# The low part of v: from VectorE's subtraction to a matmul by minus one and a ScalarE drain

## The chip, the cores and the metric

The kernel runs on one core of one Trainium2 chip. The metric is the device time of one execution in microseconds (us), the median of three runs. The engines are named as in the profile: PE is TensorE (PEld its weight loads), DVE is VectorE, ACT is ScalarE, POOL is GpSimd, SP is SyncE, which only issues DMAs here.

## What is computed

The reference is a time mix in the RWKV style followed by a mixture of experts, on 2 sequences of 4096 tokens with 256 channels. The change lies in the time mix. Cut to what matters:

```python
xx = shifted(x) - x                       # the token before, minus this one
m  = tanh((x + xx*maa_x) @ maa_w1)        # "hid"
mw, mk, mv, mr = m @ maa_w2               # four mixes
xw, xk, xv, xr = (x + xx*(maa_n + mn) for n in "wkvr")
r, k, v = xr @ W_r, xk @ W_k, xv @ W_v
w = decay + tanh(xw @ decay_w1) @ decay_w2
# per head of 16 channels, token by token:
kv = outer(k_t, v_t)
y_t = r_t @ (S + u * kv);   S = exp(-exp(w_t)) * S + kv
y = layernorm(y) @ W_o;     x = layernorm(x + y)
# then 32 experts, two for each token, and a last layernorm
```

Here v is needed twice: as it is (`v_full`, for the u term), and spread so that each of the 16 value channels of a head meets all 16 key channels. The kernel spreads v with a matmul by a 0/1 matrix (`pick_v`) in the fp32r format. That format keeps fewer digits than fp32, so v is split: a high part, which is v rounded to fp32r, and a low part, which is v minus the high part, rounded to fp32r in its turn. The two lie above one another in `v_stack`, and one matmul adds them up again.

## The kernel before

The 8192 tokens are worked in 16 chunks of 512. The time mix runs in rounds, written out without a loop in the program. Round i has 16 steps p. In step p, DVE multiplies two spread rows of v by k (L877) and scans them along the 512 tokens (L884). Beside the scans of chunk i, round i carries stage A of chunk i+1 (all that makes w, k, v and r) and stage C of chunk i-1 (layernorm, W_o, the residual, the second layernorm, the gate, and the places of the tokens among the experts). Every step has two slots, 2p and 2p+1. The table `AT` (L333) says in which slot a piece of stage A is issued, and `C_AT` (L347) the same for stage C. Each engine runs through the same slots in its own program, in order, and semaphores tie the engines together. A prologue (`chunks`, L441) runs stage A of chunk 0 alone. Round 0 has no stage C, rounds 1 to 14 have both, and round 15 has no stage A.

The pieces of stage A share two banks of PSUM in turn (`pa_of`, L362): the pieces in the order of `AT` take bank 0, bank 1, bank 0 and so on. PE may fill a bank only when the piece before it in that bank was drained (`a_fill`, L478, and `wait_drained`, L369). V0 and V1 are the two halves of v (slots 15 and 16), mr0 and mr1 the halves of the r mix (slots 18 and 19). V0 and mr0 share a bank, V1 and mr1 the other.

V as it is before the change: PE multiplies xv by W_v into the bank (L531). ACT, in the same slot, copies the bank to `v_parts[:, 0]` as fp32r (the high part, L1059, semaphore `v_high`) and to `v_full` as fp32 (L1060, `v_kept`). Three slots later (`LATER["V"]`, L338, so slots 18 and 19, both in step 9) DVE subtracts the high part from the bank into `v_parts[:, 1]` (L789), which frees the bank. SP waits for both halves and issues four DMAs from `v_parts` to `v_stack` (`stack_v`, L384). PE needs `v_stack` first in step 15 of the round, for the next chunk (`spread_v`, L601).

What PE issues in steps 6 to 12 of a round, in this order (the helper names are those of the tensor block):

- step 6: the spread for step 7, K0 (L531, wk_sb), a sum over a group of scans (`reduce_y`, L612 and L619), K1; step 7: the spread for step 8 (L609), a turn of the normed y back (L563), V0 (L531, wv_sb), another turn.
- step 8: the spread for step 9, V1, `reduce_y`, then W_o on half of the tokens (wo0, L571).
- step 9: the spread for step 10, mr0 (L515), mr1 (L515), wo1 (L571).
- step 10: the spread for step 11, e0 (L537), `reduce_y` with its end (L625), e1 (L537).
- step 11: the spread for step 12, R0 (L531, wr_sb); step 12: the spread for step 13, R1, `reduce_y`, which starts a new sum in `ypsum` and so waits until ACT has kept the last one (`keep_y`, L1149).

On ACT the drains of mr0 and mr1 (L1044) stand in slots 18 and 19, the second layernorm's root (L1109) in slot 22, the drain of R0 (L1072) and the second layernorm itself (L1120) in slot 23, and `keep_y` at the start of step 12. On DVE the residual adds (z0, z1, L817) stand in slots 18 and 20, the inverse of the second root (L804) in slot 23. On POOL, the mixes (L1261, L1263) stand one slot behind the drains of ACT or DVE; the product of four scans with r (`multiply`, L1277) stands in every second step, and `multiply` of a round's last group comes behind the scans of step 15. Behind that stands the scatter of finished rows (`stage_c` of POOL, L1281, L1310).

DVE's piece that the change removes:

```python
dve.wait_ge(v_high, ...); dve.wait_ge(v_kept, ...)
dve.tensor_tensor(v_parts[:, 1, h, :], pa_of(f"V{h}"), v_parts[:, 0, h, :].bitcast(F32),
                  ALU.subtract).then_inc(drained_sem(f"V{h}"), 1)
```

Of the kernel before, what the change touches and what calls it, by code (L numbers as in the profile page):

```python
# [16 lines left out]
F32 = mybir.dt.float32  # L17
BF16 = mybir.dt.bfloat16
F32R = mybir.dt.float32r
U32 = mybir.dt.uint32  # L20
ALU = mybir.AluOpType
ACT = mybir.ActivationFunctionType
AX = mybir.AxisListType

P = 128
# [6 lines left out]
def stage_value(index, per_stage, within):  # L32

    return index * per_stage + within
# [59 lines left out]
def time_mix(nc, x_rows, sums, xe_dram, maa_x, maa_w, maa_k, maa_v, maa_r, maa_w1, maa_w2, decay,  # L94
# [7 lines left out]
    NH = C // P  # L102
# [21 lines left out]
    with ExitStack() as ctx:  # L124
        def sb(name, shape, dt=F32):
            return ctx.enter_context(nc.sbuf_tensor(name, shape, dt))
# [4 lines left out]
        def sem(name):  # L131
            return ctx.enter_context(nc.semaphore(name))
# [20 lines left out]
        gate_sb = sb("gate_sb", [P, NH, E])  # L153
        gate_bias = sb("gate_bias", [P, E])
        pick_v = sb("pick_v", [P, JG, P], F32R)
        sum_y = sb("sum_y", [P, QUAD, 32])
        sum_head = sb("sum_head", [P, HS, HPH])
        sum_own = sb("sum_own", [P, NH, P])
# [65 lines left out]
        hid_split = sem("hid_split")  # L224
        hid_set = sem("hid_set")
        v_kept = sem("v_kept")
        weighed = sem("weighed")
        seen_set = sem("seen_set")
        fresh_set = sem("fresh_set")
# [105 lines left out]
              "B0": 27, "B1": 28}  # L335
        FA = {name: k for k, name in enumerate(AT)}

        LATER = {"hid": 3, "V": 3, "B": 3}  # L338
        NA = len(FA)
        NAB = NA // 2  # L340
        assert NA % 2 == 0
# [20 lines left out]
        def pa_of(name):  # L362

            return pa[:, FA[name] % 2, :]

        def drained_sem(name):
            return a_drained[FA[name] % 2]
# [88 lines left out]
        def _(pe):  # L456
# [25 lines left out]
            def stage_a(i, par, s):  # L482
                if s == AT["x0"]:
                    pe.wait_ge(x_loaded, stage_value(i, 16, 16))
                for h in range(NH):
                    if s == AT[f"x{h}"]:
                        a_fill(i, f"x{h}")
                        for q in range(TPC):
                            last = pe.transpose(pa_of(f"x{h}")[:, q * P:(q + 1) * P], x_tok[:, q, h * P:(h + 1) * P],
                                                ident[:])  # L490
                        last.then_inc(a_full, 1)
                if isinstance(i, int) and i == 0:
                    first_constants(s)
                if s == AT["hid"]:
                    a_fill(i, "hid")
                    wait_drained(pe, i, "x1")
                    wait_drained(pe, i, "x0")
                    pe.wait_ge(x_moved, stage_value(i, 1, 1))
                    for h in range(NH):
                        pe.matmul(pa_of("hid"), w1_sb[:, h, :], xT[:, h, 1:TC + 1], start=h == 0, stop=False)  # L500
                    for h in range(NH):
                        last = pe.matmul(pa_of("hid"), w1_before[:, h, :], xT[:, h, 0:TC], start=False,
                                         stop=h == NH - 1)
                    last.then_inc(a_full, 1)
                for f, n in enumerate(MIXES):
                    for h in range(NH):
                        if s == AT[f"m{n}{h}"]:
                            a_fill(i, f"m{n}{h}")

                            for k, (wp, hp) in enumerate(((0, 0), (1, 0), (0, 1))):  # L510
                                if f == 0 and h == 0 and k == 0:
                                    pe.wait_ge(hid_split, stage_value(i, 1, 1))
                                if f == 0 and h == 0 and k == 2:
                                    wait_drained(pe, i, "hid")
                                last = pe.matmul(pa_of(f"m{n}{h}"), w2_sb[:, wp, f, h * P:(h + 1) * P],  # L515
                                                 hid_parts[:, hp, :], start=k == 0, stop=k == 2)
                            last.then_inc(a_full, 1)
                if s == AT["dw"]:
                    a_fill(i, "dw")
                    pe.wait_ge(mixed, stage_value(i, MIX * NH, NH))  # L520
                    for h in range(NH):
                        last = pe.matmul(pa_of("dw")[0:DDEC, :], dw1_sb[:, h, :], xm[:, XM_OF["w"], h, :],
                                         start=h == 0, stop=h == NH - 1)
                    last.then_inc(a_full, 1)
                for n, w_sb, order in (("K", wk_sb, 1), ("V", wv_sb, 2), ("R", wr_sb, 3)):
                    for h in range(NH):
                        if s == AT[f"{n}{h}"]:
                            a_fill(i, f"{n}{h}")
                            pe.wait_ge(mixed, stage_value(i, MIX * NH, (order + 1) * NH))
                            for g in range(NH):  # L530
                                last = pe.matmul(pa_of(f"{n}{h}"), w_sb[:, g, h * P:(h + 1) * P],  # L531
                                                 xm[:, XM_OF[n.lower()], g, :], start=g == 0, stop=g == NH - 1)
                            last.then_inc(a_full, 1)
                for h in range(NH):
                    if s == AT[f"e{h}"]:
                        a_fill(i, f"e{h}")
                        pe.matmul(pa_of(f"e{h}"), dw2_sb[:, h * P:(h + 1) * P], hid_w[:], start=True, stop=True  # L537
                                  ).then_inc(a_full, 1)
                    if s == AT[f"B{h}"]:
                        a_fill(i, f"B{h}")  # L540
                        pe.wait_ge(rk_done, stage_value(i, NH, h + 1))
                        pe.matmul(pa_of(f"B{h}"), sum_own[:, h, :], xx[:, h, :],
                                  start=True, stop=True).then_inc(a_full, 1)
# [162 lines left out]
        def _(dve):  # L706
# [28 lines left out]

            dve.wait_ge(pool_const, PICK_AT)
            nc.vector.tensor_copy(pick_v[:], pick_raw).then_inc(pick_set, 1)
            def late_constants():
                dve.wait_ge(s_const, N_CONST)
                dve.wait_ge(s_w, 16 * len(loads))  # L740
                for g in range(NH):
                    last = nc.vector.tensor_copy(
                        wv_sb[:, g, :].rearrange("p (a j h) -> p a j h", a=NH, j=HS),
                        xm[:, 0, g, 0:C].rearrange("p (a h j) -> p a j h", a=NH, j=HS))
                last.then_inc(wv_ordered, 1)
                for h in range(NH):
                    nc.vector.tensor_scalar(sum_own[:, h, :], sum_head[:].rearrange("p j h -> p (j h)"),
                                            u_col[:, h:h + 1], None, ALU.mult).then_inc(own_set, 1)
                dve.wait_ge(pick_set, 1)
                dve.wait_ge(wv_ordered, 1)  # L750
                dve.wait_ge(wo_ordered, NH)
                for half, bank in enumerate((vb[:, 0, 0, :], pc)):
                    nc.vector.tensor_copy(wo_sb[:, half, :], bank[:, 0:C]).then_inc(wo_kept, 1)
                    nc.vector.tensor_copy(g_col[:, half:half + 1], bank[:, C:C + 1]).then_inc(wo_kept, 1)
                    nc.vector.tensor_copy(b_col[:, half:half + 1], bank[:, C + 1:C + 2]).then_inc(wo_kept, 1)
                dve.wait_ge(wo_kept, 3 * NH)

            def stage_a(i, par, s):
# [22 lines left out]
                if s == AT["hid"] + LATER["hid"]:  # L781
                    dve.wait_ge(hid_split, stage_value(i, 1, 1))
                    dve.tensor_tensor(hid_parts[:, 1, :], pa_of("hid"), hid_parts[:, 0, :].bitcast(F32), ALU.subtract  # L783
                                      ).then_inc(drained_sem("hid"), 1)
                for h in range(NH):
                    if s == AT[f"V{h}"] + LATER["V"]:
                        dve.wait_ge(v_high, stage_value(i, NH, h + 1))
                        dve.wait_ge(v_kept, stage_value(i, NH, h + 1))
                        dve.tensor_tensor(v_parts[:, 1, h, :], pa_of(f"V{h}"), v_parts[:, 0, h, :].bitcast(F32),  # L789
                                          ALU.subtract).then_inc(drained_sem(f"V{h}"), 1)  # L790
                for h in range(NH):
                    if s == AT[f"B{h}"] + LATER["B"]:
                        dve.wait_ge(a_full, stage_value(i, NA, FA[f"B{h}"] + 1))
# [193 lines left out]
        def _(act):  # L987
# [23 lines left out]
            def stage_a(i, par, s):  # L1011
# [17 lines left out]
                if isinstance(i, int) and i == 0 and s == AT["mv0"]:  # L1029
                    act.wait_ge(s_w, 16 * len(loads))  # L1030
                    act.wait_ge(s_const, N_CONST)
                if s == AT["hid"]:
                    drain(i, "hid")

                    act.activation(pa_of("hid"), pa_of("hid"), ACT.Tanh).then_inc(hid_set, 1)
                    act.wait_ge(hid_set, stage_value(i, 1, 1))
                    act.activation(hid_parts[:, 0, :], pa_of("hid"), ACT.Copy).then_inc(hid_split, 1)
# [797 lines left out]
```

## Time and profile before

| | us |
|---|---|
| median of three runs | 2292.96 |
| the three runs | 2294.53, 2292.96, 2291.90 |
| span of the profiled execution, first to last instruction | 2290.2 |
| the rest of the median, around the span | 2.8 |
| time mix, from the start to the last round's end | some 1240 |
| experts and the last norm | the rest |

The profiled execution has no other time listed than its span; the 2.8 us are the median's distance from it.

The profile's page shows shares of each engine over the whole span. Those mix the time mix, where DVE is the busiest, with the experts, where PE is. For this change a stretch inside the time mix is read, and within it the timeline of one round on each engine: start, duration, engine and line, what is written from what, and in brackets how long the engine sat idle ahead of it and what ended that. "x4" says that four like instructions are merged into one row. Instructions on one engine overlap a little, so the distance between two starts is the price of one in a row, not its duration.

### The profile page before, as it was taken

The numbers are of one execution on the slowest core, as the hardware profiler recorded it, in microseconds if no ns is written. First come the engines' busy times: TensorE is split into PE (matmuls) and PEld (weight loads), VectorE is DVE, ScalarE is ACT, GpSimd is POOL, SyncE is SP. The second block draws the span as 40 slices with busy tenths as digits, with TensorE's granted clock in tenths as the row PEclk, the third lists the DMA queues.
The fourth block names the chain that finished last, engine by engine and source line by source line (L and its number), as shares of the span: only waits on it lengthen the run. The fifth ranks groups of instructions, "written<-read, shape, count | busy, mean of one in ns | idle before, by whom it ended". The sixth has DMA issues, their size and how long they took to land. (4 is left out here: it accounts for less than half of the span.)

```text
span 2290.2 us, 30789 instructions
## 1 busy us (share of the span) xinstructions
PE 1911.8 (83%) x9894; PEld 1324.9 (58%) x9894; DVE 1816.3 (79%) x3065; ACT 1089.8 (48%) x2114; POOL 1377.6 (60%) x947
## 2 busy tenths in 40 slices
PE   6887778778877887788866499999999999999980
PEld 2333433333333433334323399999999999999970
DVE  3999999999999999999996466666666666666645
ACT  2244454445543554445432355555555555555536
POOL 4767778778877787778774144444444444444440
PEclk9999999999999899999976699999999999999995
DMA  8831211121112111211110355454544554555427
GB/s 213 215 72 47 65 29 56 47 65 37 47 46 62 42 48 35 62 51 36 40 53 30 102 124 123 122 122 120 122 122 116 121 121 120 119 123 120 119 51 294
DMA packets 160587, 209.28 MB, mean 91 GB/s; under 512 B 12813, under 2 KB 136113, under 8 KB 160497
## 3 DMA queue, kind: packets, MB, share of 16 engines
q1 hardware_dynamic: 106160, 143.07, 21.3%
q0 software_dynamic: 28672, 34.78, 8.9%
q10 hardware_dynamic: 25664, 30.35, 4.9%
q8 instruction: 41, 0.67, 0.1%
q14 instruction: 50, 0.40, 0.1%
HBM read 118.65 MB, written 75.53 MB: 85 GB/s over the span
## 5 line engine op out<-in xcount | busy, mean ns | idle before, releaser
L884 DVE TENSOR_TENSOR_SCAN S<-wT,S,vb 128x512 f32<-128x512 f32 x512 | 624.6, 1261 | 0.0
L1277 POOL TENSOR_TENSOR prod<-S,rT 128x2048 f32<-128x2048 f32 x128 | 536.5, 4198 | 137.2 <-DVE S L884 136.6
L1517 PE MATMUL up<-x_parts,w_parts 128*128 128x308 f32 x3072 | 464.0, 307 | 1.5 <-DVE x_parts L1630 1.5
L1532 PE MATMUL down<-w_parts,h_parts 128*128 128x512 f32 (+1 forms) x1280 | 452.6, 396 | 0.0
L1517 PEld LDWEIGHTS up<-x_parts,w_parts 128*128 128x128 f32 x3072 | 439.1, 189 | 4.2 <-issue 1.8
L1592 POOL TENSOR_TENSOR ye<-ye,weight 128x256 f32<-128x256 f32 (+1 forms) x160 | 197.9, 1237 | 383.7 <-DVE ye L1686 383.7
L1570 ACT ACTIVATE h_full<-up,b_now 128x616 f32<-128x616 f32 x256 | 198.8, 777 | 420.8 <-PE up L1517 409.3
L1600 POOL DMA_INDIRECT sums<-ye,sum_at x160 | 283.5, 1772 | 147.3 <-POOL ye L1592 136.0
L1673 DVE TENSOR_TENSOR h_parts<-h_full,h_parts 128x616 fp32r<-128x616 f32 x256 | 206.7, 808 | 192.6 <-ACT h_parts L1570 192.3
L1535 PE MATMUL down<-w_parts,h_parts 128*128 128x256 f32 (+1 forms) x1280 | 357.4, 279 | 0.0
L877 DVE TENSOR_TENSOR vb<-vb,kT 128x512 f32<-128x512 f32 x512 | 327.5, 685 | 22.9 <-PE vb L609 22.8
L609 PE MATMUL vb<-v_stack,pick_v 128*128 128x512 f32 x512 | 211.0, 496 | 117.0 <-DVE S L884 117.0
L1532 PEld LDWEIGHTS down<-w_parts,h_parts 128*128 128x128 f32 (+1 forms) x1280 | 235.2, 184 | 65.4 <-DVE h_parts L1673 7.9
L1535 PEld LDWEIGHTS down<-w_parts,h_parts 128*128 128x128 f32 (+1 forms) x1280 | 235.5, 184 | 0.0
L609 PEld LDWEIGHTS vb<-v_stack,pick_v 128*128 128x128 f32 x512 | 90.5, 204 | 209.6 <-DVE S L884 163.3
L619 PE MATMUL ypsum<-prod,sum_y 128*32 128x512 f32 x1024 | 158.5, 695 | 57.0 <-POOL prod L1277 28.9
L1570 ACT ACTIVATE h_parts<-up,b_now 128x616 fp32r<-128x616 f32 x256 | 196.6, 768 | 0.0
L1263 POOL TENSOR_TENSOR xm<-xm,xT 128x512 f32<-128x512 f32 x128 | 138.2, 1089 | 27.1 <-DVE xm L778 22.1
L515 PE MATMUL pa<-hid_parts,maa_w_sb 128*128 128x512 f32 x384 | 132.6, 450 | 24.3 <-DVE hid_parts L783 14.7
L1310 POOL DMA_INDIRECT expert_in_rows<-x_row,put_slot x120 | 118.6, 989 | 48.4 <-issue 34.5
L1683 DVE TENSOR_TENSOR ye<-down,b_sb 128x256 f32<-128x256 f32 (+1 forms) x160 | 68.0, 425 | 92.4 <-PE down L1535 91.0
L515 PEld LDWEIGHTS pa<-hid_parts,maa_w_sb 128*128 128x128 f32 x384 | 69.7, 198 | 80.5 <-issue 23.2
(229 smaller groups left out, 2671.4 us busy)
## 6 DMA issues: line engine op xcount, KB each, us to landing
w_raw<-in_L_ffn_w_dram SPq DMA_DIRECT2D x64, 1024.0 KB, 8.1
expert_in_rows<-y_tok ACTq DMA_DIRECT2D x30, 652.5 KB, 9.3
xe<-expert_in_rows SPq DMA_DIRECT2D x32, 522.0 KB
v_stack<-v_parts SPq DMA_DIRECT2D x64, 256.0 KB, 4.5
x_tok<-in_L_attn_x_dram SPq DMA_DIRECT2D x16, 512.0 KB, 3.8
x_res<-in_L_attn_x_dram SPq DMA_DIRECT2D x16, 512.0 KB, 3.8
rows<-sums SPq DMA_DIRECT2D x16, 512.0 KB, 6.5
out_dram<-rows ACTq DMA_DIRECT2D x16, 512.0 KB, 4.7
```

The costliest lines, as they stand in the source:

```text
L515: last = pe.matmul(pa_of(f"m{n}{h}"), w2_sb[:, wp, f, h * P:(h + 1) * P], hid_parts[:, hp, :], start=k == 0, stop=k == 2)
L609: pe.matmul(vb[:, p % 2, g, :], pick_v[:, j % JG, :], v_stack[:, par, half, j // JG, :], start=True, stop=True).then_inc(vb_full, 1)
L877: dve.tensor_tensor(vb[:, p % 2, g, :], vb[:, p % 2, g, :], kT[:, par, half, :], ALU.mult).then_inc(kv_done, 1)
L884: dve.tensor_tensor_scan(line[:, 1:TC + 1], wT[:, par, half, :], vb[:, p % 2, g, :], line[:, 0:1], ALU.mult, ALU.add).then_inc(scanned, 1)
L1277: pool.tensor_tensor(prod[:, q % 2], S[:, q % RING, :, 0:TC], rT[:, par, half, None, :].to_broadcast([P, QUAD, TC]), ALU.mult).then_inc(pr ...
L1517: last = pe.matmul(up[:, f % 2, half, 0:HC], w1_parts[:, par, wp, k, f * P:(f + 1) * P], x_parts[:, par, xp, k, half * HC:(half + 1) * HC] ...
L1532: pe.matmul(down[0:m, (par * TILES + t) % 2, :, :], h_parts[:, 0, f, t * P:t * P + m], w2_parts[:, par, :, f, :], start=f == 0, stop=False)
L1535: last = pe.matmul(down[0:m, (par * TILES + t) % 2, 0, :], h_parts[:, 1, f, t * P:t * P + m], w2_parts[:, par, 0, f, :], start=False, stop ...
L1570: act.activation(out.rearrange("p (a b) -> p a b", a=2), up[:, f % 2, :, 0:HC], ACT.Gelu, bias=b1_now[:, par, f:f + 1]).then_inc(gelu_done, 1)
L1592: pool.tensor_tensor(ye[0:m, par, t, :], ye[0:m, par, t, :], weight[0:m, par, t:t + 1].to_broadcast([m, C]), ALU.mult).then_inc(y_weighed, 1)
L1600: pool.indirect_dma_start(out=sums[:, :], out_offset=bass.IndirectOffsetOnAxis(ap=sum_at[0:m, par, t:t + 1], axis=0), in_=ye[0:m, par, t, ...
L1673: dve.tensor_tensor(h_parts[:, 1, f, :], h_full[:, f % 2, :], h_parts[:, 0, f, :].bitcast(F32), ALU.subtract).then_inc(h_low, 1)
```

## The change

The low part is now made by PE. `minus_one` is the identity times minus one, as fp32r, made once by DVE from `ident`. Two slots after V (`LATER["V"]` goes from 3 to 2: slots 17 and 18), PE waits for both of ACT's copies and multiplies the high part by `minus_one` onto V's bank, without clearing it, so that the bank holds v minus its high part. ACT, in the same slot, waits for that and copies the bank to `v_parts[:, 1]`, which frees the bank. DVE's subtraction is gone. In PE's program the new matmul stands ahead of the mixes and of stage C of its slot: for V0 between `reduce_y` of step 8 and wo0, for V1 between the spread of step 9 and mr0. In ACT's program the new copy of V1 stands ahead of the drain of mr0.

```diff
+        minus_one = sb("minus_one", [P, P], F32R)
...
+        v_lowered = sem("v_lowered")
+        minus_set = sem("minus_set")
...
-        LATER = {"hid": 3, "V": 3, "B": 3}
+        LATER = {"hid": 3, "V": 2, "B": 3}
...
+                for h in range(NH):
+                    if s == AT[f"V{h}"] + LATER["V"]:
+                        if i == 0 and h == 0:
+                            pe.wait_ge(minus_set, 1)
+                        pe.wait_ge(v_high, stage_value(i, NH, h + 1))
+                        pe.wait_ge(v_kept, stage_value(i, NH, h + 1))
+                        pe.matmul(pa_of(f"V{h}"), minus_one[:], v_parts[:, 0, h, :], start=False, stop=True,
+                                  skip_group_check=True).then_inc(v_lowered, 1)
                 for f, n in enumerate(MIXES):
...
+            nc.vector.tensor_scalar(minus_one[:], ident[:], -1.0, None, ALU.mult).then_inc(minus_set, 1)
...
-                for h in range(NH):
-                    if s == AT[f"V{h}"] + LATER["V"]:
-                        dve.wait_ge(v_high, stage_value(i, NH, h + 1))
-                        dve.wait_ge(v_kept, stage_value(i, NH, h + 1))
-                        dve.tensor_tensor(v_parts[:, 1, h, :], pa_of(f"V{h}"), v_parts[:, 0, h, :].bitcast(F32),
-                                          ALU.subtract).then_inc(drained_sem(f"V{h}"), 1)
...
+                for h in range(NH):
+                    if s == AT[f"V{h}"] + LATER["V"]:
+                        act.wait_ge(v_lowered, stage_value(i, NH, h + 1))
+                        act.activation(v_parts[:, 1, h, :], pa_of(f"V{h}"), ACT.Copy
+                                       ).then_inc(drained_sem(f"V{h}"), 1)
                 if s == AT["hid"]:
                     drain(i, "hid")
```

## Rows read from the trace of the kernel before

**Rows 1.** The page: busy time of each engine, share of the span, instructions.

```profile
PE 1911.8 (83%) x9894; PEld 1324.9 (58%) x9894; DVE 1816.3 (79%) x3065; ACT 1089.8 (48%) x2114; POOL 1377.6 (60%) x947
```

**Rows 2.** Windows: busy PE, PEld, DVE, ACT, POOL; granted clock, DMA share, GB/s.

```profile
270.00:1100.00 830.00, 664.99 (x2722) 316.12 (x2715) 782.09 (x1204) 393.43 (x981) 660.96 (x423) 0.94 0.17 49
598.00:602.00 4.00, 3.54 (x5) 1.03 (x6) 4.00 (x7) 0.00 (x0) 3.85 (x4) 0.58 0.00 0
```

**Rows 3.** Groups by line on DVE: the subtraction.

```profile
L789 DVE TENSOR_TENSOR v_parts<-pa,v_parts 128x512 fp32r<-128x512 f32 x32 | 21.9, 684 | 15.7 <-ACT v_full L1060 15.7
```

**Rows 4.** Timeline of POOL: last product of rounds 1, 3, 4 and 14.

```profile
193.00 4.18 POOL L1277 TENSOR_TENSOR prod<-S,rT 128x2048 f32<-128x2048 f32 x1 [6.74 <-DVE S L884]
...
343.41 4.18 POOL L1277 TENSOR_TENSOR prod<-S,rT 128x2048 f32<-128x2048 f32 x1 [6.74 <-DVE S L884]
...
417.52 4.20 POOL L1277 TENSOR_TENSOR prod<-S,rT 128x2048 f32<-128x2048 f32 x1 [6.74 <-DVE S L884]
...
1168.26 4.21 POOL L1277 TENSOR_TENSOR prod<-S,rT 128x2048 f32<-128x2048 f32 x1 [6.73 <-DVE S L884]
```

**Rows 5.** Timeline of PE in round 4, steps 6 to 12.

```profile
374.00 1.95 PE L531 MATMUL pa<-xm,wk_sb 128*128 128x512 f32 x4 [1.21 <-POOL xm L1263]
...
382.12 0.71 PE L609 MATMUL vb<-v_stack,pick_v 128*128 128x512 f32 x2
382.67 1.88 PE L531 MATMUL pa<-xm,wv_sb 128*128 128x512 f32 x4
...
385.47 1.99 PE L571 MATMUL pc<-wo_sb,yT 128*128 128x256 f32 x8
...
387.76 0.86 PE L515 MATMUL pa<-hid_parts,maa_w_sb 128*128 128x512 f32 x3
388.85 0.96 PE L515 MATMUL pa<-hid_parts,maa_w_sb 128*128 128x512 f32 x3 [0.22 <-DVE v_parts L789]
...
398.61 1.96 PE L531 MATMUL pa<-xm,wr_sb 128*128 128x512 f32 x4 [1.80 <-POOL xm L1263]
...
404.67 1.06 PE L619 MATMUL ypsum<-prod,sum_y 128*32 128x512 f32 x8 [1.92 <-ACT y_sum L1149]
```

**Rows 6.** Timeline of ACT in the same round.

```profile
385.07 0.59 ACT L1060 ACTIVATE v_full<-pa 128x512 f32<-128x512 f32 x1
388.66 0.69 ACT L1044 ACTIVATE xm<-pa,mu 128x512 f32<-128x512 f32 x1 [2.99 <-PE pa L515]
```

**Rows 7.** Timeline of POOL in the same round.

```profile
389.43 1.28 POOL L1261 TENSOR_TENSOR xm<-xm,xx 128x512 f32<-128x512 f32 x1 [2.45 <-ACT xm L1044]
...
397.38 1.09 POOL L1263 TENSOR_TENSOR xm<-xm,xT 128x512 f32<-128x512 f32 x1
```

**Rows 8.** Timeline of DVE in the same round.

```profile
383.15 0.69 DVE L789 TENSOR_TENSOR v_parts<-pa,v_parts 128x512 fp32r<-128x512 f32 x1 [0.38 <-ACT v_full L1060]
...
387.50 0.69 DVE L817 TENSOR_TENSOR x_row<-pc,x_res 128x512 f32<-128x512 f32 x1
...
399.18 0.18 DVE L804 RECIPROCAL rstd<-rstd 128x4 f32<-128x4 f32 x1 [0.75 <-ACT rstd L1109]
...
406.59 1.29 DVE L877 TENSOR_TENSOR vb<-vb,kT 128x512 f32<-128x512 f32 x2 [0.16 <-PE vb L609]
```

**Rows 9.** Timeline of PE in round 7: K0.

```profile
598.46 3.60 PE L531 MATMUL pa<-xm,wk_sb 128*128 128x512 f32 x4 [1.93 <-POOL xm L1263]
```

**Rows 10.** Timelines of PE (mr1) and DVE (step 12) in round 0.

```profile
96.16 1.08 PE L515 MATMUL pa<-hid_parts,maa_w_sb 128*128 128x512 f32 x3 [3.17 <-DVE v_parts L789]
...
105.40 1.30 DVE L877 TENSOR_TENSOR vb<-vb,kT 128x512 f32<-128x512 f32 x2 [2.21 <-PE vb L609]
```

**Rows 11.** Timelines of PE (mr0), ACT and POOL (mr0) in the prologue.

```profile
37.99 0.96 PE L515 MATMUL pa<-hid_parts,maa_w_sb 128*128 128x512 f32 x3 [0.25 <-DVE v_parts L789]
...
38.27 0.59 ACT L1060 ACTIVATE v_full<-pa 128x512 f32<-128x512 f32 x1
...
39.76 1.28 POOL L1261 TENSOR_TENSOR xm<-xm,xx 128x512 f32<-128x512 f32 x1 [5.83 <-ACT xm L1044]
```

## The prediction

> **What bounds the kernel now.** The page comes first: DVE 79% busy, PE 83% [rows 1]. That mixes two stages, so I read the windows of the time mix next: from 270 to 1100 DVE is busy 782.1 of 830.0 us, 94%; PE has 665.0, POOL 661.0, ACT 393.4 [rows 2]. By busy time alone DVE is the bound, and the subtraction is 32 instructions of 0.684 [rows 3].
>
> The timeline of one round on each engine says otherwise. I start from POOL's last product of a round, which waits for DVE's last scan [rows 4], and follow round 4 from 343.41. POOL then works without a gap worth naming (the product, the scatter, two products, four mixes) until PE's K0 at 374.00, which waits for POOL (idle 1.21) [rows 5]. From K0 PE is in a row: sums, V0, V1, turns, wo0 at 385.47, mr0 at 387.76, with mr0 done at 388.62 [rows 5]. ACT drains it 0.04 later, at 388.66 [rows 6]; POOL takes that at 389.43, after 2.45 idle, and ends mr1's mix at 397.38 + 1.09 = 398.47 [rows 7]; PE's R0 starts at 398.61 after 1.80 idle [rows 5]; ACT drains R0, norms and keeps y; PE's sum waits 1.92 for that at 404.67 [rows 5]; the spread behind it on PE reaches DVE, which waited 0.16, at 406.59 [rows 8]. DVE runs steps 14 and 15 and POOL's next last product starts at 417.52 [rows 4]. The loop is closed: 74.11 us, and each link starts within 0.2 us of the one before. DVE stands in it for the last 11 us alone.
>
> Where DVE subtracts (383.15 and 388.1, step 9), it runs ahead of PE. It waited 0.38 before V0's subtraction; its z0 starts at 387.50, when PE's wo0 ends (385.47 + 1.99 = 387.46); and it waits 0.75 at 399.18 for a root behind PE's e1 [rows 5, 8]. So DVE has over 1 us to spare here, and what it saves becomes waiting.
>
> **The change, part by part.** The sum is made on the span, 2290.2; the three runs' median lies 2.8 above it, and I carry the differences over to 2293.0.
>
> *Removed: two subtractions in a round.* In rounds 1 to 14 they are worth nothing, by the loop above: DVE would wait at z0 for wo0. If that cover were gone, they would be worth 2 x 0.684 + 0.38 = 1.75 a round.
>
> *Added on PE: two matmuls, both inside the loop.* V0's stands ahead of wo0, V1's ahead of mr0, so mr0 starts two matmuls later. Nearest row: two spreads of the same shape and format, 382.12, next start 382.67: 0.55, so 0.27 each [rows 5]. Their inputs are there: ACT's copies of V1 end at 385.66 [rows 6]. I take 0.54 for mr0, R0, y and the end of the round. Bounds: the next shape up is a plain fp32 product, two instructions of 1.88 / 4 = 0.47, so 0.94 each and 1.9 a round; below, nothing in the loop shrinks by it, so 0. At mr1 the wait of 0.22 for DVE [rows 5] goes, but mr1's mix is behind POOL's product anyway.
>
> *Added on ACT: two copies of 0.59.* V0's falls into the 2.99 that ACT idles before 388.66 [rows 6]. V1's is the tight one: its matmul starts at 387.76 + 0.27 = 388.03, ends 0.71 - 0.27 = 0.44 later, the copy ends at about 389.1, and mr0 ends on PE at 388.62 + 0.54 = 389.16. Cover 0.05; without it each tenth of lateness at ACT goes straight into the loop.
>
> *Moved: the wait for the bank.* PE now waits for ACT ahead of wo0 and of mr0. Behind that wait stand wo0, the spread for step 10 and mr0; in rounds 1 to 14 ACT is done over 2 us before (V1: 385.66 for 388.03). SP's four DMAs for v start some 0.3 later; they are wanted in step 15, over 20 us on. POOL's queue is not passed. `minus_one` is one short DVE instruction in the prologue, long before V0.
>
> *Prologue.* Here PE has nothing to put between. mr0 started at 37.99, once V0 was subtracted. Now it stands behind V1's matmul, which waits for ACT's copy at 38.27 + 0.59 = 38.86, plus 0.44: about 39.4 with ACT's low copy. POOL's mix at 39.76 follows it [rows 11], then R0 and all of round 0: +1.4 (0 to 2).
>
> *Round 0.* It has no stage C and the old wait is real: PE stood 3.17 for V1's subtraction, and DVE later stood 2.21 for PE's spread [rows 10]. Both go, and the subtractions with them: 2.21 + 2 x 0.684 = 3.6 (1.4 to 3.6).
>
> Sum: prologue +1.4, round 0 -3.6, together -2.2; rounds 1 to 14 take 14 x 0.54 = +7.6 if a longer loop shows as a longer round.
>
> *Does it show?* Rounds are not equal. Every second one, from 3 to 13, six in all, runs K0's or R0's four matmuls at TensorE's lower level, 1.2 GHz. Round 7 is one: K0 in 3.60 where round 4 has 1.95, granted clock 0.58 there, after PE had stood 1.93 instead of 1.21 [rows 2, 5, 9]. Such a round takes 1.7 more. Yet two neighbours always sum to much the same: 193.00 to 343.41 is 150.4, and 13 rounds from 193.00 to 1168.26 take 975.3, 75.02 each [rows 4]. A round of 74.1 is followed by one that the clock stretches; the clock fills rounds up to about 75.0. A loop of 74.1 + 0.54 = 74.65 is still under that. So I take it that the low stretches come less often (some 4 fewer in 14 rounds, 7.6 / 1.7) and the average stays at 75.0: rounds 1 to 14 cost 0, between 0 and 7.6. The Trainium skill (TensorE: Matmul & The Clock Gate, Part 1) says that throttled is the clock's default and activity releases it; by that more work on PE means fewer low stretches, and the sum would be the same -2.2.
>
> Forecast: 2293.0 - 2.2 = 2290.8, say 2291.
>
> **The rivals.**
>
> *The loop grows and the clock gives nothing back (slower).* Place: PE between K0 and mr0; price 0.54 a round, 14 rounds; it decides where low stretches stay as many as now. For it: the links of rows 5 to 8 have no slack. Against it: the constant sum of two rounds. 2293.0 - 2.2 + 7.6 = 2298.4.
>
> *DVE is the bound after all (faster).* Then 2 x 0.684 + 0.38 leaves each of 14 rounds, 24.5, and 2.2 from the ends: 2266. For it: 94% busy. Against it: DVE's 0.75 wait in every round and POOL's 6.74 in front of its last product, which DVE's part of the loop sets, not step 9. The Trainium skill (Perfetto Trace Analysis, Identifying the Most-Contended Engine) says that the engine with the highest occupancy is the one to relieve first; by that this rival is the forecast, 2266. The trace speaks against it here: it has DVE both busiest and waiting.
>
> *The matmul isn't the cheap one, or ACT's copy comes late.* At 0.94 each, 1.9 a round outruns what the clock can take back: 74.1 + 1.9 = 76.0, a full 1.0 over 75.02, 14 rounds, 2293.0 - 2.2 + 13.7 = 2304.5, and more with low stretches on top. The identical format of the spreads speaks against it.
>
> **How the numbers follow.** A measurement here can tell some 0.2%, 4.6 us, from no change. Forecast 0.60: its own range is 2287 to 2295, since where the low stretches fall is worth two of them (3.4); 0.10 of the 0.60 lies below 2288.4. Slower loop 0.28, range 2295 to 2303, two thirds of it above 2297.6. DVE bound 0.08. Dear matmul 0.04. Faster 0.10 + 0.08 = 0.18; slower 0.18 + 0.04 + a little = 0.23; same 0.59. The range takes the forecast's and most of the slower loop: 2286.5 to 2300.
>
> **What would show it.** Right: L789 gone, about 30 matmuls at 0.27 apart in rounds; DVE standing over 1 us at z0 (L817) or the root (L804) in each round, with its busy time down by 21 and its idle time up by as much; mr0 to R0 as now; shortest round 74.6 where it was 74.1; fewer of the four-matmul rows at 3.5 or more; round 0 without the 2.21. The slower loop: as many low stretches as now, mean round 75.5. DVE bound: z0 without a wait, rounds near 73.3. Wrong altogether: mr0 waiting on ACT, or R0 not waiting for POOL.

## The result and the profile after

The changed kernel takes 2304.2 us (median of four runs, 2298.6 to 2309.2) beside 2292.4 for the kernel before on the same chip: a ratio of 1.005, 95% interval 1.0034 to 1.0067. It is 11.8 us slower. The forecast was 2291.0 with a range up to 2300.0, so the result lies outside and on the side of the slower rival, 6 us beyond that rival's 2298.4. The profile shown here is of the fastest of the four runs (2298.6, span 2297.0); the first experiment has a profile of a slower run of the same kernel (2308.5). Three single executions among the experiments below (one repeat, four repeats, fillers 2 and 7 in the changed kernel) took 2583.6 to 8927.8 us at a mean granted clock of 0.20 to 0.73 and are left out of every time here.

The page after, busy time of each engine, then the windows of the same stretch as in [rows 2]:

```profile
PE 1929.5 (84%) x9926; PEld 1338.8 (58%) x9926; DVE 1795.5 (78%) x3034; ACT 1108.0 (48%) x2146; POOL 1377.1 (60%) x947
```

```profile
270.00:1100.00 830.00, 673.79 (x2732) 324.97 (x2733) 765.90 (x1183) 405.85 (x1003) 659.08 (x419) 0.93 0.17 48
```

DVE's busy time fell by 20.8 [rows 1], as meant; PE's rose by 17.7 and ACT's by 18.2. The mean granted clock of the stretch is 0.93 where it was 0.94 [rows 2].

The timeline of PE in round 6 of the changed kernel, K0 to R0, is to be laid beside [rows 5]:

```profile
529.01 1.95 PE L542 MATMUL pa<-xm,wk_sb 128*128 128x512 f32 x4 [0.80 <-POOL xm L1274]
...
540.48 0.50 PE L514 MATMUL pa<-v_parts,minus_one 128*128 128x512 f32 x1
540.82 1.89 PE L582 MATMUL pc<-wo_sb,yT 128*128 128x256 f32 x8
...
543.00 0.39 PE L514 MATMUL pa<-v_parts,minus_one 128*128 128x512 f32 x1
543.23 1.81 PE L526 MATMUL pa<-hid_parts,maa_w_sb 128*128 128x512 f32 x6
...
554.08 1.96 PE L542 MATMUL pa<-xm,wr_sb 128*128 128x512 f32 x4 [2.04 <-POOL xm L1274]
```

L514 is the new matmul. From its start to the next row are 0.34 and 0.23 us. K0 to mr0 was 13.76 (374.00 to 387.76) and is 14.22, so the loop grew by 0.46; most of the other 0.11 came back at wo0, whose distance to the spread behind it fell from 1.64 to 1.54. K0 to R0 was 24.61 and is 25.07: the same 0.46. R0's wait grew from 1.80 to 2.04.

ACT and POOL in the same round, beside [rows 6, 7]:

```profile
543.43 0.60 ACT L1041 ACTIVATE v_parts<-pa 128x512 fp32r<-128x512 f32 x1 [1.82 <-PE pa L514]
544.13 0.69 ACT L1055 ACTIVATE xm<-pa,mu 128x512 f32<-128x512 f32 x1
```

```profile
544.90 1.27 POOL L1272 TENSOR_TENSOR xm<-xm,xx 128x512 f32<-128x512 f32 x1 [2.95 <-ACT xm L1055]
```

The new copy for V1 ends at 544.03, just ahead of mr0's drain at 544.13. That drain starts 0.90 after mr0, as before (387.76 to 388.66), so ACT's copy costs the loop nothing. mr1, merged with mr0 in the row above, does wait for that copy: its first matmul starts at 544.08, some 0.16 late. Before, DVE's subtraction had held it for 0.40 (388.85 instead of 388.45).

DVE's waits in the same round, beside [rows 8]:

```profile
542.75 0.69 DVE L823 TENSOR_TENSOR x_row<-pc,x_res 128x512 f32<-128x512 f32 x1 [1.41 <-PE pc L582]
...
554.42 0.18 DVE L810 RECIPROCAL rstd<-rstd 128x4 f32<-128x4 f32 x1 [1.34 <-ACT rstd L1120]
...
562.07 1.30 DVE L883 TENSOR_TENSOR vb<-vb,kT 128x512 f32<-128x512 f32 x2 [0.41 <-PE vb L620]
```

What DVE saved became waiting: it now stands 1.41 at z0 (no wait shown before), 1.34 at the root (was 0.75) and 0.41 at the spread (was 0.16).

POOL's last products mark the rounds, as in [rows 4]:

```profile
194.73 4.20 POOL L1288 TENSOR_TENSOR prod<-S,rT 128x2048 f32<-128x2048 f32 x1 [6.75 <-DVE S L890]
...
722.56 4.21 POOL L1288 TENSOR_TENSOR prod<-S,rT 128x2048 f32<-128x2048 f32 x1 [6.74 <-DVE S L890]
...
797.48 4.20 POOL L1288 TENSOR_TENSOR prod<-S,rT 128x2048 f32<-128x2048 f32 x1 [6.74 <-DVE S L890]
...
874.12 4.19 POOL L1288 TENSOR_TENSOR prod<-S,rT 128x2048 f32<-128x2048 f32 x1 [6.74 <-DVE S L890]
...
1173.52 4.20 POOL L1288 TENSOR_TENSOR prod<-S,rT 128x2048 f32<-128x2048 f32 x1 [6.74 <-DVE S L890]
```

The same 13 rounds take 978.8 us, 75.29 each, where they took 75.02; the shortest is 74.57 (was 74.08), and they begin 1.7 later than before. Where R0's four matmuls stand in these rounds is seen in the timeline of PE:

```profile
105.38 3.52 PE L542 MATMUL pa<-xm,wr_sb 128*128 128x512 f32 x4 [3.06 <-POOL xm L1274]
...
175.40 2.37 PE L542 MATMUL pa<-xm,wr_sb 128*128 128x512 f32 x4 [2.04 <-POOL xm L1274]
...
401.56 3.24 PE L542 MATMUL pa<-xm,wr_sb 128*128 128x512 f32 x4 [2.04 <-POOL xm L1274]
...
778.58 1.96 PE L542 MATMUL pa<-xm,wr_sb 128*128 128x512 f32 x4 [2.04 <-POOL xm L1274]
...
853.42 3.75 PE L542 MATMUL pa<-xm,wr_sb 128*128 128x512 f32 x4 [2.04 <-POOL xm L1274]
```

Four matmuls at 2.4 GHz take 1.96 (granted clock 1.00 from 778.6 to 780.5), wholly at 1.2 GHz 3.75 (0.50 from 853.4 to 857.2); values between are a change of level on the way. A row of four over 2.2 us is called low below. Ahead of the R0 at 853.42 PE had worked in a row from 835.0 to 851.4 at a granted clock of 1.00; the clock fell within the wait of 2.04.

The round from 722.56 to 797.48 holds the R0 of 1.96 and takes 74.92; the next one holds the 3.75 and takes 76.64. Rounds without a low row take 74.57 to 74.92, and the difference is POOL's: from the last product to the first DMA of the scatter it took 7.85 in the shortest round (949.15 to 957.00) and 8.19 here (722.56 to 730.75), and one small copy there (L1303) shows 1.27 instead of 0.18. Why is not known. In this run R0 was low in seven of the 14 rounds from round 1 on, and K0 in none; before it was R0 in two and K0 in four.

### The profile page after: what moved, and what is told of

Its sections match the earlier page's. It is cut to its first block and busy times, and to the rows that moved or that the text cites. A ratio compares the mean times of both kernels' runs of the same rounds, so it can differ in the third digit from the quotient of the medians.

```text
span 2297.0 us, 30854 instructions
## 1 busy us (share of the span) xinstructions
PE 1929.5 (84%) x9926; PEld 1338.8 (58%) x9926; DVE 1795.5 (78%) x3034; ACT 1108.0 (48%) x2146; POOL 1377.1 (60%) x947
## 5 line engine op out<-in xcount | busy, mean ns | idle before, releaser
L883 DVE TENSOR_TENSOR vb<-vb,kT 128x512 f32<-128x512 f32 x512 | 327.2, 684 | 23.6 <-PE vb L620 23.6
L526 PEld LDWEIGHTS pa<-hid_parts,maa_w_sb 128*128 128x128 f32 x384 | 72.3, 204 | 74.3 <-issue 27.3
```

Of the source, the lines that this page charges most:

```text
L883: dve.tensor_tensor(vb[:, p % 2, g, :], vb[:, p % 2, g, :], kT[:, par, half, :], ALU.mult).then_inc(kv_done, 1)
```

## The experiments

Times are medians of runs on one chip for each group; ratios are to the kernel before in that group (2292.9 to 2295.2).

### The changed kernel again, and the change taken apart

**The changed kernel, unchanged.**

> The changed kernel once more, unchanged, for its spread and a second profile. Theory (PE's two matmuls stand in the loop between K0 and mr0, 0.46 a round, and low clock at R0 adds to single rounds): shortest round 74.6 again, time between 2297 and 2310, and the profile's rounds over 75 are those with R0's four matmuls over 2.0. Rival (a cost that is the same in each run, of ACT's copies or the waits): all runs within 3 us of each other.

Measured 2306.5, ratio 1.0054 (1.0041 to 1.0067). The timelines of PE and POOL (last products of rounds 1 and 14) of this run:

```profile
527.80 3.60 PE L542 MATMUL pa<-xm,wk_sb 128*128 128x512 f32 x4 [1.94 <-POOL xm L1274]
...
554.51 3.01 PE L542 MATMUL pa<-xm,wr_sb 128*128 128x512 f32 x4 [2.03 <-POOL xm L1274]
...
630.38 3.64 PE L542 MATMUL pa<-xm,wr_sb 128*128 128x512 f32 x4 [2.00 <-POOL xm L1274]
...
706.96 1.95 PE L542 MATMUL pa<-xm,wr_sb 128*128 128x512 f32 x4 [2.00 <-POOL xm L1274]
```

```profile
194.46 4.20 POOL L1288 TENSOR_TENSOR prod<-S,rT 128x2048 f32<-128x2048 f32 x1 [6.76 <-DVE S L890]
...
1183.58 4.18 POOL L1288 TENSOR_TENSOR prod<-S,rT 128x2048 f32<-128x2048 f32 x1 [6.73 <-DVE S L890]
```

Before, a low row was in K0 or in R0, never in both of one round. Here one round has both (527.80 and 554.51), the next has R0 again, the third has none, and this order comes back: 13 rounds take 989.1, 76.09 each. Every round over 75 has a low R0, as expected, and the five runs lie between 2301.4 and 2308.5, so the rival, a cost that is the same in each run, falls. The 13.9 us above the kernel before (975.3) can be counted. The loop: 13 x 0.46 = 6.0. The low rows: nine of R0 and three of K0 in these rounds stand 16.6 us above 1.95 in all; before it was two and four, together about 9.9; so 6.7 more. Sum 12.7 of 13.9; the rest is about what the rounds took longer between POOL's last product and K0, 401.2 in all where it was 399.6.

**TensorE's place alone.** The kernel before, subtraction and all, with mr0's first matmul issued twice more ahead of mr0, its result overwritten:

```diff
                                 last = ...
+                                if n == "r" and h == 0 and k == 0:
+                                    for _ in range(2):
+                                        pe.matmul(pa_of("mr0"), w2_sb[:, 0, f, 0:P], hid_parts[:, 0, :],
+                                                  start=True, stop=True)
```

> The kernel before, with mr0's first matmul issued two times more ahead of mr0, and DVE's subtraction kept. Theory (PE's place in the loop): K0 to mr0's last matmul longer by 0.5, shortest round 74.6, time 2295 to 2310. Rival (the hand-over to ACT and the wait for the bank cost it): shortest round 74.1, time 2291 to 2294.

Measured 2304.9, ratio 1.0046 (1.0034 to 1.0058). In its profile R0 is low in ten of 14 rounds and K0 in two. Two small matmuls in that place make the whole loss with DVE's subtraction kept. So taking the subtraction from DVE is worth nothing that shows.

**All but TensorE's part.** The changed kernel without the two lowering matmuls: ACT copies the bank twice, so the low part repeats the high part, and the subtraction is left out.

```diff
-                        pe.matmul(pa_of(f"V{h}"), minus_one[:], v_parts[:, 0, h, :], start=False, stop=True,
-                                  skip_group_check=True).then_inc(v_lowered, 1)
...
-                        act.wait_ge(v_lowered, stage_value(i, NH, h + 1))
+                        act.wait_ge(v_kept, stage_value(i, NH, h + 1))
```

> The changed kernel without PE's two matmuls: ACT copies the bank twice, so the low part repeats the high part and the subtraction is left out. Theory: loop as before, shortest round 74.1 or up to 0.2 less, time 2287 to 2293. Rival 1 (DVE is the bound): rounds near 72.5, time 2266 to 2272. Rival 2 (ACT's copies and the bank's hand-over cost it): time over 2297.

Measured 2294.3, ratio 1.0006 (0.9997 to 1.0015); the shortest round is 74.13. With DVE relieved and PE's place as before the time is that of before: the rival that had DVE as the bound falls, and so does a late ACT copy. One thing here counts against a simple story of R0: its wait is 2.26 in this kernel, longer than in the changed one, R0 was low in six of 14 rounds and K0 in one, and still the rounds average 75.1, as each stretched round was followed by one of 74.1 to 74.7.

**How the loss grows with the number.** The same repeats ahead of mr0 in the kernel before, one and four instead of two (`range(1)`, `range(4)`).

> The kernel before with ONE unread repeat of mr0's first matmul ahead of mr0 (two repeats gave +11.4 us, where the loop itself grew by 0.46 a round). Loop and nothing more (each matmul costs its own 0.23 a round, 14 rounds): +3.2 us, 2297. Proportional to what two cost: +5.7, 2299. The clock's low stretches fall by the round's length, and a loop of 74.3 can still be evened out to 75.0 a round: +0 to +1, 2293 to 2294.5, low rows still alternate round by round, never K0 and R0 in one round.

> The kernel before with FOUR unread repeats of mr0's first matmul ahead of mr0; the loop grows by 4 x 0.23 = 0.92 a round. Loop and nothing more: +12.9, 2306. Proportional to what two cost: +23, 2316. The loss of two was low stretches that came to lie in both K0 and R0 of one round, and how they fall is a matter of the round's length and not of the added work: shortest round 75.0, and the mean anywhere from 75.1 (2294) to 76.7 (2317); a result at or under that of two repeats (2305) speaks for this and against the proportional one.

Measured 2300.0, ratio 1.0035 (1.0024 to 1.0045), and 2313.9, ratio 1.0115 (1.0088 to 1.0143). One, two and four repeats give +7.2, +11.4 and +21.1, not far from proportional. There is no step up to which the clock takes it in: one costs more than its 14 x 0.23 = 3.2, though two of its eight runs stand at 2294, and four cost 1.6 times their 12.9. The guess that four would cost no more than two was wrong. With four, R0 was low in twelve of 14 rounds and K0 in none; one of its rows:

```profile
938.64 3.75 PE L535 MATMUL pa<-xm,wr_sb 128*128 128x512 f32 x4 [2.28 <-POOL xm L1267]
```

**The same work behind mr0.** Two repeats in the kernel before, but of mr1's first matmul, ahead of mr1:

```diff
+                                if n == "r" and h == 1 and k == 0:
+                                    for _ in range(2):
+                                        pe.matmul(pa_of("mr1"), ...)
```

> The kernel before with two unread matmuls of the same kind BEHIND mr0, ahead of mr1, where POOL works on products for some 6 us before it wants mr1. They are the same work for TensorE as the two ahead of mr0, which gave +11.9. Loop theory: nothing, 2290 to 2295; the wait ahead of R0 shrinks from 1.80 to 1.3. Rival, that two more matmuls cost 12 wherever they stand: 2305.

Measured 2292.8, ratio 0.9990 (0.9981 to 0.9999). A row of R0 in it:

```profile
549.32 1.95 PE L535 MATMUL pa<-xm,wr_sb 128*128 128x512 f32 x4 [1.38 <-POOL xm L1267]
```

The same two instructions cost 11.4 ahead of mr0 and nothing behind it, where the profile has five low rows in 14 rounds (six before). Behind mr0 they fill part of the wait ahead of R0 (1.38 here, 1.80 before); ahead of mr0 they move POOL's mix, and PE waits the longer.

**One lowering matmul behind mr0.** In the changed kernel V1's lowering and its copy go one slot later. V0's has to stay, as mr0 takes V0's bank.

```diff
-                    if s == AT[f"V{h}"] + LATER["V"]:
+                    if s == AT[f"V{h}"] + LATER["V"] + h:
```

> The changed kernel with V1's lowering and ACT's copy of it one slot later (19), behind mr0 instead of ahead of it; V0's has to stay ahead, as mr0 takes V0's bank. One lowering matmul is left in the loop. If a matmul ahead of mr0 costs what the repeats did (one +7.2, two +11.9): +6 to +8, 2299 to 2301, K0 to mr0 13.99. If the loss comes from both lowerings together or from ACT's copies: 2304 as before. If one matmul alone is evened out by the clock: 2293.

Measured 2296.8, ratio 1.0011 (1.0002 to 1.0020): 3.1 over the kernel before, about half of what was expected. Two rows of PE:

```profile
525.96 1.95 PE L542 MATMUL pa<-xm,wk_sb 128*128 128x512 f32 x4 [0.21 <-POOL xm L1274]
...
550.77 1.96 PE L542 MATMUL pa<-xm,wr_sb 128*128 128x512 f32 x4 [0.72 <-POOL xm L1274]
```

K0 to R0 is 24.81, 0.20 over before, 14 x 0.20 = 2.8, which is close to the 3.1. That is luck: the rounds take 74.9 to 75.6, not 74.3. R0's wait is down to 0.72, as mr1 now waits 1.03 for V1's copy (542.08), and no row of R0 or K0 is low from round 1 on. But with mr1 the second layernorm's root comes later too: DVE waits 1.42 for it (552.41) and then works to the end of the round without a wait, so that R0 to the last product takes 19.48 where it took 18.91. The added 0.20 and 0.57 stand against the low rows that are gone. So this run does not price one matmul alone.

### Unread matmuls that keep TensorE at work

In these, PE issues matmuls into the bank that it is about to write, ahead of its wait for POOL; their results are overwritten.

```diff
+                            for _ in range({"K0": nk, "R0": nr}.get(f"{n}{h}", 0)):
+                                pe.matmul(pa_of(f"{n}{h}"), w2_sb[:, 0, 0, 0:P], hid_parts[:, 0, :],
+                                          start=True, stop=True)
                             pe.wait_ge(mixed, stage_value(i, MIX * NH, (order + 1) * NH))
```

**The changed kernel, nk 4 and nr 7.**

> The changed kernel, with matmuls that nobody reads in the time that PE stands ahead of K0 (4) and of R0 (7). Theory (single rounds are long because K0 or R0 runs at the low clock after PE stood): R0's four at 1.95 in every round, all rounds 74.5 to 75.0, time 2287 to 2293. Rival (the clock is not what makes the difference, or the added matmuls make K0 and R0 late): time 2298 or more.

Measured 2292.9, ratio 0.9999 (0.9990 to 1.0007). K0 and R0 are at 1.9 to 2.0 from round 1 on, and the loss is gone; after the first two the rounds take 75.03 to 75.20, not 74.6. The difference is at K0, which no longer waits for POOL: it starts at 599.52 in one round, 0.71 after POOL has ended its mix (596.68 + 2.13), since PE gets to its four unread matmuls late. In the windows PE is at its upper level at K0 and R0 (from 523), and a low stretch lies ahead of the next K0, at 588 to 597:

```profile
523.00:530.00 7.00, 6.75 (x26) 3.06 (x26) 5.79 (x8) 6.20 (x16) 6.84 (x6) 1.00 0.00 0
...
588.00:597.00 9.00, 7.29 (x21) 3.42 (x22) 9.00 (x12) 3.07 (x11) 9.00 (x5) 0.62 0.00 0
```

**The changed kernel, nk 2 and nr 7.**

> The changed kernel with unread matmuls in TensorE's two waits of a round, 2 ahead of K0 instead of the 4 of the earlier run (2292.9, rounds of 75.05, K0 0.5 late), 7 ahead of R0. Clock theory: K0 starts with POOL's end again, low rows gone, every round 74.6: 2286 to 2288, and 14 x 0.46 = 6 over the same fillers in the kernel before. Rival, that two are too few and K0 goes low again in some rounds: rows of 3.5 at K0, 2293 to 2304.

Measured 2294.8, ratio 1.0007 (0.9998 to 1.0016): no shorter, against the expectation. No row of K0 or R0 is low from round 1 on, and the rounds take 74.67 to 75.66, 75.1 in the mean. What remains above 74.6 is not in the rows of K0 or R0: in nine of 13 rounds PE comes to K0 late (1.88 without a wait), and in three others the matmuls behind R1 are slow (a pair of spreads 1.20 at 554.99 where it is 0.71), so that R0 to the last product takes 20.1 instead of 18.9.

**The changed kernel with fillers at one place: R0 alone (0 and 7), K0 alone (2 and 0).**

> The changed kernel with 7 unread matmuls ahead of R0 alone (none ahead of K0). Theory: of the 11.8 us, 6.4 (14 x 0.46) are the longer loop and the rest is R0's matmuls at the lower level, which the longer wait ahead of R0 (2.04 where it was 1.80) brings on. Then R0 stands at 1.98 in every round, and the time falls by 5 or more, to 2299 or less; if a loop of 74.6 is then stretched to 75.0 at most, 2293 to 2296. Rival, that the low stretch moves to K0 as soon as R0 is kept busy: rows of 3.5 at K0, 2299 to 2304.

> The changed kernel with 2 unread matmuls ahead of K0 alone. Theory as for the run with R0 alone: K0 was seldom low in the changed kernel and R0 was; with R0's wait untouched R0 stays partly low (2.4 to 3.8 for four) and the time stays at 2299 to 2306. Rival, that K0 is where the loss comes from: 2293 to 2296.

R0 alone: 2292.9, ratio 0.9996 (0.9987 to 1.0005). K0 alone: 2308.4, ratio 1.0061 (1.0048 to 1.0074). Here are two rows of PE with R0 filled (rounds 0 and 6), then POOL's last product of round 1 and of round 14 in the same run, then two rows of PE with K0 filled:

```profile
103.57 1.98 PE L545 MATMUL pa<-xm,wr_sb 128*128 128x512 f32 x4 [1.38 <-POOL xm L1277]
...
549.06 1.98 PE L545 MATMUL pa<-xm,wr_sb 128*128 128x512 f32 x4 [0.34 <-POOL xm L1277]
```

```profile
190.95 4.21 POOL L1291 TENSOR_TENSOR prod<-S,rT 128x2048 f32<-128x2048 f32 x1 [6.75 <-DVE S L893]
...
1168.44 4.21 POOL L1291 TENSOR_TENSOR prod<-S,rT 128x2048 f32<-128x2048 f32 x1 [6.74 <-DVE S L893]
```

```profile
603.69 3.56 PE L545 MATMUL pa<-xm,wk_sb 128*128 128x512 f32 x4 [1.38 <-POOL xm L1277]
...
630.37 2.88 PE L545 MATMUL pa<-xm,wr_sb 128*128 128x512 f32 x4 [2.04 <-POOL xm L1277]
```

R0's wait is the place. With it filled, the whole loss goes, though the loop is still 0.46 longer; one row of K0 is low. With K0's filled and R0's not, nothing is won: R0 is low in seven of 14 rounds, and K0 in two even so.

**The kernel before with fillers: both places (2 and 6), R0 alone (0 and 6).**

> The kernel before (subtraction on VectorE) with unread matmuls that keep TensorE at work in its two waits of a round: 2 ahead of K0, 6 ahead of R0. Clock theory: K0's and R0's four matmuls always at 1.95 to 2.0, every round 74.1, so 13 x (75.02 - 74.1) = 12 less: 2279 to 2283; if the fillers make K0 or R0 late by 0.2, 2284. Rival, that rounds of 75.0 are set by something else than the clock: 2293. Rival, that the fillers take as much as they give (they did ahead of K0 with four: K0 started 0.5 behind POOL): 2290 or more.

> The kernel before with 6 unread matmuls ahead of R0 alone. Its low rows were K0's in four rounds and R0's in two. If keeping R0 busy is enough: rounds of 74.1 with a few of 75.8, 2280 to 2286, as with fillers at both places (2285). If K0's low rows then come every second round: 2291 to 2293.

Both: 2285.0, ratio 0.9960 (0.9948 to 0.9973). R0 alone: 2289.7, ratio 0.9971 (0.9960 to 0.9981). Both beat the two kernels under study, by some 0.3 to 0.4% of the kernel before, and both fall short of what was hoped for (2279 to 2284 and 2280 to 2286). Two fillers ahead of K0 do not always keep it at the upper level: in the profile of both places, its slowest run, K0 is low in three rounds. With R0 alone filled, eleven of the 13 rounds take 74.0 to 74.4; the best run at both places took 2279.7. Filled alike, the kernel before is still ahead of the changed one: 3.2 us at R0 alone, 9.9 at both places. The loop's 14 x 0.46 = 6.4 lies between the two.

### wo0 behind mr0

wo0 is 1.89 to 1.99 of PE ahead of mr0 that POOL's mix does not need. It goes to slot 18 in the changed kernel, in the same with fillers (2 and 7), and in the kernel before.

```diff
-        C_AT = {..., "wo0": 17, ...}
+        C_AT = {..., "wo0": 18, ...}
```

> The changed kernel with wo0 in slot 18, so behind mr0 (wo0 is 1.89 to 1.99 of TensorE and is not needed by POOL's mix). mr0 can start some 1.5 earlier, when ACT's high copy of V1 ends and V1's lowering is done; K0 to mr0 12.5 instead of 14.22. Loop theory: the loop falls from 74.6 to 73.3 or to what DVE allows (its waits at z0 1.41, the root 1.34, the spread 0.40 leave it about 1 to 1.5), 14 rounds, 14 to 20 less if low stretches stay as many: 2284 to 2290. Rival, that z0, now later, holds DVE: no gain, 2304. Rival, that shorter rounds are stretched to 75.0 by the clock as before: 2293.

> The same (changed kernel, wo0 behind mr0) with unread matmuls, 2 ahead of K0 and 7 ahead of R0. Loop and clock theory together: no low K0 or R0, rounds of 73.3 to 74: 2270 to 2280. If wo0's place gains nothing: as the changed kernel with these fillers, 2295.

> The kernel before (subtraction on VectorE) with wo0 behind mr0. If DVE, which had 0.75 + 0.38 + 0.16 to spare in a round and waited for wo0 at z0, now ends last: the loop falls by at most 1 and z0 sets it, 2285 to 2293, and the changed kernel with the same move is faster by what its DVE saves. If DVE's relief is worth nothing here either: faster than the changed kernel with the same move by 6 to 12.

Measured 2292.6 (ratio 0.9995, 0.9986 to 1.0004), 2291.0 (0.9990, 0.9981 to 0.9999) and 2294.9 (1.0003, 0.9994 to 1.0012). The 2270 to 2290 that were hoped for in the changed kernel did not come. In the changed kernel with wo0 moved, K0 to R0 falls to 23.6, but DVE now waits for wo0 in one piece, and two of POOL's products wait for DVE:

```profile
688.42 0.69 DVE L823 TENSOR_TENSOR x_row<-pc,x_res 128x512 f32<-128x512 f32 x1 [3.07 <-PE pc L582]
```

```profile
698.83 4.20 POOL L1288 TENSOR_TENSOR prod<-S,rT 128x2048 f32<-128x2048 f32 x1 [2.33 <-DVE S L890]
...
706.14 4.18 POOL L1288 TENSOR_TENSOR prod<-S,rT 128x2048 f32<-128x2048 f32 x1 [0.63 <-DVE S L890]
```

From z0 to the end of the round DVE has no further wait worth naming: z0, moved later, has made DVE the end of the loop. Rounds take 74.5. It brings the changed kernel back to the time of before, and the kernel before gains nothing by it. With the same move the changed kernel is 2.3 us ahead of the kernel before on the same chip: where DVE ends the round, as in both of these, the work taken from it seems to count.

## Why the prediction missed

*What bounds the kernel; the two subtractions worth nothing in rounds 1 to 14: right.* DVE's waits grew as written, and the runs with PE's part alone and without it give +11.4 and +0.8. The Trainium skill (Perfetto Trace Analysis, Identifying the Most-Contended Engine) says to relieve the engine with the highest occupancy first; the measurement speaks against it here: DVE, 94% busy, lost 20.8 us of work and the time rose by 11.8, and with DVE relieved but no matmul added it was the time of before (ratio 1.0006).

*Two matmuls at 0.54, inside the loop: right, slightly too dear.* They take 0.46. ACT's copies cost the loop nothing, as said; the cover, worked out as 0.05, was 0.10 (544.03 to 544.13).

*"Does it show?": the step that failed.* The prediction took the constant sum of two neighbouring rounds for a rule: "the clock fills rounds up to about 75.0", low stretches come less often, rounds 1 to 14 cost 0. The runs showed the opposite: low rows became more, ten of R0 and three of K0 in the 14 rounds of the slower profiled run and seven and none in the fastest, where it had been two and four. One repeat already costs 7.2. Of the 13.9 us in the slower run's 13 rounds, 6.0 are the loop and 6.7 the added low rows. So the rival "the loop grows and the clock gives nothing back" had the right place and price, and even it was short, since the clock took about as much again.

The rows of before held a hint that was not followed. The prediction saw that mr1's wait for DVE would go and stopped there. But mr1 is now held for 0.16 where it was 0.40, so PE is through with its work ahead of R0 only 0.22 later, and POOL's mix ends the whole 0.46 later: R0's wait had to grow by 0.24, from 1.80 to the 2.04 that every round shows. Where mr1 is not held at all it is longer still (2.24 with the two repeats, 2.26 without the two matmuls). More work for PE made PE's idle time ahead of R0 longer. Filling that wait removes the loss, filling K0's does not.

The Trainium skill (TensorE: Matmul & The Clock Gate, Part 1) says that the lower level is the default and activity releases it. The unread matmuls agree: with them R0 stands at 1.98 in every round. The use that the prediction made of it, more work hence fewer low rows, does not: the same two matmuls gave more low rows ahead of mr0 (twelve, where it was six), and not behind it (five). Where the work stands counted, not its sum.

*Prologue +1.4 and round 0 -3.6: mis-sized.* POOL's first product of the time mix came 2.1 later (64.59 instead of 62.50), and from there to the end of round 1 only 0.4 was gained, so that round 1 ended 1.7 later instead of 2.2 earlier. Part of it has the same cause: PE, no longer held at mr1, came to R0 early, stood 3.06 there, and R0 ran at the lower level, 3.52 (105.38), where it had taken 1.88 without a wait. With R0's wait filled, R0 is back at 1.98, and from the first product to the end of round 1 (62.83 to 190.95) 2.4 are gained over the kernel before [rows 4]. So R0's low rows had eaten some 2 of the forecast 3.6. That this run's round 1 ends 2.05 earlier than before does not show the -2.2, as its fillers also speed up R0 of the prologue (3.70 for eight matmuls, 5.37 in both kernels without them).

*Range and chances.* Slower had 0.23; the range's upper end of 2300 came from the slower rival without more low rows. A case in which the clock takes on top of the loop was missing but for a remark.

*Still open.* Why the low rows fall as they do. The kernel without the two matmuls has the longer wait at R0 (2.26), low rows of R0 in six rounds, and an average of 75.1 all the same, so the wait's length alone does not decide; nor does the loop's, since with R0 filled a loop of 74.6 gives 75.19, 0.17 over the kernel before. Only kernels with both showed the loss.

Averages near 75.0 recur in several kernels, but they are no level that the clock fills rounds up to. They are made of different parts, here as means of the 13 rounds:

| us | last product to K0 | K0 to R0 | R0 to last product | round |
|---|---|---|---|---|
| kernel before | 30.74 | 25.12 | 19.16 | 75.02 |
| the same, wo0 behind mr0 | 30.71 | 23.81 | 20.52 | 75.04 |
| changed, V1's lowering behind mr0 | 30.82 | 24.81 | 19.48 | 75.11 |
| changed, fillers 4 and 7 | 31.23 | 24.90 | 18.93 | 75.07 |

The first has six low rows and the others have none from round 1 on: DVE ends the round in the second and third, and in the fourth K0 is late. So the agreement that the prediction took for a rule is chance as far as these four show.

## What to carry to other kernels

An engine can be 94% busy and not be what the time hangs on; follow one round around its loop, and price an added instruction by the place where it stands in it, not by its engine's share. Work added ahead of a hand-over to another engine lengthens the wait on the way back, and on TensorE the matmuls after that wait may then run at half clock; look at the two together. Regular rounds are an observation, not a rule: before a price is set to zero because "the clock evens it out", ask what would hold the pattern when the loop changes.

## What was not expected of the hardware

Two matmuls of some 0.23 us each per round cost 11.4 us over 14 rounds, nearly twice what they take, and one, two and four unread ones in that place cost 7.2, 11.4 and 21.1. Six to seven unread matmuls ahead of R0 were worth 5.5 us in the kernel before and all of the 11.8 in the changed one. Runs of the changed kernel spread over 10.6 us (2298.6 to 2309.2) where those of the kernel before stay within some 5 to 7 in each group of experiments: the same program falls into different sequences of low rows, as the two profiles of it show.
